# First head of a gated delta-rule attention kernel: inverse norms by Ln, Exp and a Newton step, smaller clearings, q/k stages joined, mix matrix loaded by v head

### Which function is being tuned?

```python
x = x + attn(cond(x, sets, weights), ...)          # cond: einsum('bct,bcd->bdt', x, weights[sets])
x = x + ffn(cond2(x, ..., adapters), W1, W2, W3)   # behind all heads

# attn, T = 32:
q, kk, v = split(silu(conv4(x @ W_qkv.T)))         # causal convolution with 4 taps
q, kk = l2norm(repeat(q, 2)), l2norm(repeat(kk, 2))
beta = sigmoid(x @ W_b.T)
decay = exp(-exp(A_log) * softplus(x @ W_a.T + dt_bias))
def step(state, inp):
    state = state * d_t
    delta = (v_t - k_t @ state) * b_t
    state = state + outer(k_t, delta)
    return state, q_t @ state
y = rmsnorm(o * silu(z)) * norm_w                  # z = x @ W_z.T, per head
out = y @ W_out.T
```

### Which lines change?

- The first head's norms: VectorE reads the squares, ScalarE takes Ln and then Exp with the scale -0.5, VectorE adds one Newton step in four operations, behind the gate sums. GpSimd's four power operations for that head are gone. The other heads keep theirs.
- `first_of` is cleared by VectorE instead of GpSimd, and of `mix` only the lower left quarter is cleared.
- The low half of the first v and z weights is formed on GpSimd within the steps of the solve instead of ahead of it. (A piece of the list below is a whole step; `BEFORE_STEPS` is 15 and the steps now begin at piece 10, so piece 27 is the eighteenth step.)
- Betas are stored before the sums of the decays. The exponential of the decays stands behind the second chunk of ScalarE's second q/k stage instead of the third.
- The second q/k stage (8 chunks) and the third (4) are one loop of 12, with a second buffer for the taps; the weights' high halves are formed within the loops.
- The mix matrix is loaded for v head 0 and then for v head 1, with a semaphore each for the first seven chunks.
- x of chunk 1 is loaded behind the gathered matrix, and ScalarE has one tiny operation ahead of its first wait.

```diff
--- before.py
+++ after.py
...
@@ -75,6 +77,7 @@
         wqk_hi = sb("wqk_hi", [P, 4, P], F32R)
         wqk_lo = sb("wqk_lo", [P, 4, P], F32R)
         taps_qk = sb("taps_qk", [P, 2, TAPS])
+        taps_next = sb("taps_next", [P, 2, TAPS])
         wvz_in = sb("wvz_in", [P, 8 * P + 8])
         wvz_hi = sb("wvz_hi", [P, 8, P], F32R)
         wvz_lo = sb("wvz_lo", [P, 8, P], F32R)
@@ -159,6 +163,8 @@
         wab_hi, wab_lo = (w[:, :, :].rearrange("p a b -> p (a b)")[:, 0:KH * 3 * AB].rearrange("p (k n) -> p k n", k=KH)
                           for w in (wvz_hi, wvz_lo))
         cond_banks = ((psA[:, :], psB[:, :]), (psT[:, :], psO[:, :]), (psW[:, 0:CH], psW[:, CH:2 * CH]))
+        AT_ONCE = NCH + AHEAD
+        taps_early = lambda w: taps_next if w >= 2 * NCH else taps_qk
         gate_banks = (psS[:, :], psW[:, 0:CH])
 
 
@@ -309,13 +316,12 @@
 
             sp.dma_start(idx[:, 0:1], itok_set).then_inc(ld_idx, 16)
             load_x(0)
-            load_x(1)
             sp.wait_ge(ld_gath, 16)
             sp.dma_start(gathered_d, gath).then_inc(st_gath, 16)
             sp.dma_start(wqk_in[:, :], w_qk[0]).then_inc(ld_wqk, 16)
             sp.wait_ge(st_gath, 16)
             sp.dma_start(cw, gathered_d.rearrange("(q b) (c d) -> (b c) q d", b=QB, d=T)).then_inc(ld_cw, 16)
-            for g in range(2, NCH):
+            for g in range(1, NCH):
                 load_x(g)
             for dst, src in ((ident[:, :], ident_in), (nw[:, :], norm_w), (gate_cols[:, :], gate_col)):
                 sp.dma_start(dst, src).then_inc(ld_const, 16)
@@ -360,25 +366,25 @@
 
             def load_mix(kk, q0, q1, loaded):
                 src = mix_d[kk].rearrange("(q b) v s t -> b v s q t", b=QB)
-                for b in range(QB):
-                    for v in range(NV):
+                for v in range(NV):
+                    for b in range(QB):
                         sp.dma_start(mixT[32 * b:32 * b + 32, v, q0:q1, 32 * b:32 * b + 32],
-                                     src[b, v, :, q0:q1]).then_inc(loaded, 16)
+                                     src[b, v, :, q0:q1]).then_inc(loaded[v], 16)
 
             def load_mix_parts(kk):
 
                 sp.wait_ge(st_mix, (kk + 1) * 16)
                 if kk:
                     sp.wait_ge(o_mm, kk * NU + 1 - NV)
-                load_mix(kk, 0, NQUAD - QC, ld_mix)
+                load_mix(kk, 0, NQUAD - QC, (ld_mix, ld_mix_second))
                 if kk:
                     sp.wait_ge(o_mm, kk * NU + 1)
-                load_mix(kk, NQUAD - QC, NQUAD, ld_mix_end)
+                load_mix(kk, NQUAD - QC, NQUAD, (ld_mix_end, ld_mix_end))
 
             def load_qk(n):
                 sp.wait_ge(wqk_ready, 2 * n)
-                if n > 3:
-                    sp.wait_ge(taps_set, 2 * (n - 3))
+                if n > 1:
+                    sp.wait_ge(taps_set, 2 * (n - 1))
                 sp.dma_start(wqk_in[:, :], w_qk[n]).then_inc(ld_wqk, 16)
 
             def load_vz(kk):
@@ -389,10 +395,10 @@
 
             products(0)
             load_prods(0)
+            sp.wait_ge(betas_act, 1)
+            store_gates(gates_d[NVH:2 * NVH], graw, NVH, st_betas)
             sp.wait_ge(g_cums, 2)
             store_gates(cums_d, gtmp, 0, st_cums)
-            sp.wait_ge(betas_act, 1)
-            store_gates(gates_d[NVH:2 * NVH], graw, NVH, st_betas)
             sp.wait_ge(st_cums, 32)
             load_decays(0)
             sp.wait_ge(st_betas, 32)
@@ -579,8 +585,13 @@
                         pool.wait_ge(st_mix, kk_ * 16)
 
 
-                return ([norms]
-                        + [lambda n=n: norm_powers(n) for n in range(N_POW)]
+                def first_norms():
+
+                    pool.wait_ge(root_step, 4)
+                    pool.sem_inc(solve_chain, 1 + N_POW)
+                    done[0] += 1 + N_POW
+
+                return (([norms] + [lambda n=n: norm_powers(n) for n in range(N_POW)] if kk else [first_norms])
                         + [lambda h=h: scale_q(h) for h in range(2)]
                         + [lambda f=f, h=h: f(h) for f in (decay_q, decay_k) for h in range(2)]
                         + [scales]
@@ -622,16 +633,15 @@
 
             first_parts = solve_parts(0, 1)
             for n, piece in enumerate(first_parts):
-                if n == 1 + N_POW + 2:
-                    vz_rest(0)
-                    pool.wait_ge(g_cums, 2)
-                    pool.memset(first_of, 0.0).then_inc(zero_mix, 1)
+                if n == 1 + 2:
                     pool.wait_ge(st_cums, 32)
-                    pool.memset(mix[:, :, :, :], 0.0)
+                    pool.memset(mix[:, :, TH:T, 0:TH], 0.0)
                     pool.wait_ge(st_betas, 32)
                     differences(0)
-                if n == BEFORE_STEPS + 6:
+                if n == BEFORE_STEPS - N_POW + 6:
                     qk_rest(2)
+                if n == BEFORE_STEPS - N_POW + 16:
+                    vz_rest(0)
                 piece()
             differences(1)
 
@@ -787,7 +797,9 @@
                         pe.wait_ge(cond_lo, NCH - 1 + w)
                     qk_proj(w, w % 2, (w - w0) * CH, first)
                 for w in range(w0, w0 + n_ch - 2):
-                    qk_proj(w + 2, w % 2, (w + 2 - w0) * CH, False)
+                    if w + 2 == 2 * NCH:
+                        pe.wait_ge(wqk_ready, 6)
+                    qk_proj(w + 2, w % 2, (w + 2) % NCH * CH, False)
                     prods_of(w, w % 2)
 
             def stage1_end(w0, n_ch, between=()):
@@ -880,7 +892,9 @@
                     if not (first and j == 0):
                         sums_of(s - 1)
                     if j == 0:
-                        pe.wait_ge(ld_mix, (i + 1) * (16 * QB * NV))
+                        pe.wait_ge(ld_mix, (i + 1) * (16 * QB))
+                    if j == 1:
+                        pe.wait_ge(ld_mix_second, (i + 1) * (16 * QB))
                     if j == NU - NV:
                         pe.wait_ge(ld_mix_end, (i + 1) * (16 * QB * NV))
                     apply_mix(s, v, c * CH)
@@ -899,14 +913,11 @@
             for g in range(3, NCH):
                 gates_of(g)
             pe.wait_ge(wqk_ready, 4)
-            stage1(NCH, NCH, False)
-            stage1_end(NCH, NCH)
-            pe.wait_ge(wqk_ready, 6)
-            stage1(2 * NCH, AHEAD, False)
+            stage1(NCH, AT_ONCE, False)
             pe.wait_ge(wvz_ready, 4)
             pe.wait_ge(q_conv, EARLY - 1)
             v_proj(0, 0, 0)
-            stage1_end(2 * NCH, AHEAD)
+            stage1_end(NCH, AT_ONCE)
             run_periods(pe, period)
 
             def hadamard(j):
@@ -1018,6 +1029,17 @@
                 act.activation(wqk_hi[:, :, :], wqk_in[:, 0:4 * P].rearrange("p (a b) -> p a b", a=4),
                                ACT.Copy).then_inc(wqk_high, 2)
 
+            def qk_weights_high(n):
+
+                act.wait_ge(ld_wqk, (n + 1) * 16)
+                act.wait_ge(k_mm, n * NCH)
+                act.activation(wqk_hi[:, :, :], wqk_in[:, 0:4 * P].rearrange("p (a b) -> p a b", a=4),
+                               ACT.Copy).then_inc(wqk_high, 2)
+
+            def copy_taps(dst):
+
+                return act.activation(dst[:, :, :], wqk_in[:, 4 * P:4 * P + 8].rearrange("p (a b) -> p a b", a=2), ACT.Copy)
+
             def taps_of_half(n, a):
 
                 act.wait_ge((q_conv, k_conv)[a], n * NCH)
@@ -1032,6 +1054,8 @@
                                wqk_in[:, KH * P * a:KH * P * (a + 1)].rearrange("p (a b) -> p a b", a=KH),
                                ACT.Copy).then_inc(wqk_high, 1)
 
+            act.wait_ge(consts_set, 1)
+            act.activation(small[:, 5:6], ones[:, :], ACT.Copy)
             act.wait_ge(zero_cw, 1)
             act.wait_ge(ld_cw, 16)
             for b in range(2, QB):
@@ -1061,6 +1085,13 @@
                 act.wait_ge(g_act, 2)
                 act.activation(gtmp, gtmp, ACT.Ln, bias=1.0).then_inc(g_act, 1)
 
+            def first_root():
+
+                act.wait_ge(norms_set, 2)
+                act.activation(inv_norm[:, :, :], norm_sq[:, :, :], ACT.Ln).then_inc(root_ln, 1)
+                act.wait_ge(root_ln, 1)
+                act.activation(inv_norm[:, :, :], inv_norm[:, :, :], ACT.Exp, scale=-0.5).then_inc(root_set, 1)
+
             def betas():
 
                 act.wait_ge(g_soft, 1)
@@ -1073,7 +1104,7 @@
                     if not first:
                         act.wait_ge(rd, w - 1)
                     act.activation(qk_conv[par][a], qk_banks[par][a][:, :], ACT.Copy,
-                                   scale=taps_qk[:, a, TAPS - 1:TAPS]).then_inc(tap, 1)
+                                   scale=taps_early(w)[:, a, TAPS - 1:TAPS]).then_inc(tap, 1)
 
             def silu_qk(w, par, first):
                 if not first:
@@ -1230,16 +1261,24 @@
                     slot(j)
 
             act.wait_ge(consts_set, 1)
-            stage1(0, NCH, True)
-            qk_high(1)
```

(51 more changed lines are left out.)

### Where does the old version spend its time?

How to read it: one execution, slowest core, us unless ns; L and a number is a source line. 1 busy time by engine, 2 the same in 40 slices (tenths; PEclk the granted TensorE clock), 3 DMA queues, 4 the chain that set the end, 5 groups by cost and what they waited for, 6 DMA issues and landing times.

```text
span 2481.5 us, 71195 instructions
## 1 busy us (share of the span) xinstructions
PE 2394.4 (96%) x29120; PEld 2046.1 (82%) x29120; DVE 1950.8 (79%) x3293; ACT 1419.8 (57%) x2772; POOL 1830.4 (74%) x1824
## 2 busy tenths in 40 slices
PE   6758999999999999999999999999999999999999
PEld 5547888888888888888888888888888888888888
DVE  5676988889898989898989898989898888742222
ACT  5745666666666666666666666656665544432232
POOL 2687998898888888888888888888888981432322
PEclk9879999999999999999999999999999999999999
DMA  4212112112121211121212121212111111000000
GB/s 128 59 40 56 50 40 62 26 49 41 50 41 50 41 50 39 49 41 50 41 49 41 50 41 49 41 50 40 46 30 54 31 33 65 1 9 17 8 17 17
DMA packets 238867, 105.03 MB, mean 42 GB/s; under 512 B 218080, under 2 KB 227040, under 8 KB 234080
## 3 DMA queue, kind: packets, MB, share of 16 engines
q1 hardware_dynamic: 170832, 83.13, 12.5%
q10 hardware_dynamic: 67584, 17.05, 3.0%
q0 software_dynamic: 144, 0.52, 0.1%
HBM read 61.08 MB, written 39.58 MB: 41 GB/s over the span
## 4 chain that ended last, share of the span: by engine, by line
PE 91%; DVE 4%; ACT 2%; DMA 1%; issue 1%; POOL 1%; SPq 0%; ACTq 0%; POOLq 0%; DVEq 0%
PE psW L849 14%; PE psA L724 14%; PE psB L724 14%; PE psS L724 12%; PE psO L839 11%; PE psT L820 4%; PE psW L923 4%; PE psR L830 3%; PE psR L772 3%; PE psA L923 2%; PE psB L923 2%; PE psR L923 2%; PE psS L923 2%; PE psR L778 1%; DVE conv L1348 1%
## 5 line engine op out<-in xcount | busy, mean ns | idle before, releaser
L1348 DVE SCALAR_TENSOR_TENSOR conv<-psA,taps_v,conv 128x496 f32<-128x496 f32 (+2 forms) x768 | 548.4, 714 | 18.5 <-ACT conv L1118 0.4
L1379 DVE SCALAR_TENSOR_TENSOR acc<-psW,rstd,acc 128x256 f32<-128x256 f32 x1024 | 424.4, 477 | 140.2 <-PE psW L849 120.8
L1348 DVE SCALAR_TENSOR_TENSOR conv_half<-psS,taps_qk,conv_half 128x496 f32<-128x496 f32 (+2 forms) x648 | 462.8, 714 | 15.2
L282 POOL TENSOR_TENSOR solve<-solve,step_tmp 128x62 f32<-128x62 f32 (+17 forms) x496 | 443.4, 894 | 38.9
L620 POOL TENSOR_TENSOR rstd<-ms,half 128x4 f32<-128x4 f32 x256 | 258.7, 1011 | 236.7 <-ACT ms L1153 236.5
L280 POOL TENSOR_TENSOR step_tmp<-solve 128x62 f32<-128x62 f32 (+17 forms) x496 | 409.6, 826 | 28.1
L849 PE MATMUL psW<-wo_hi,y_halves 128*128 128x256 f32 x2048 | 396.9, 292 | 1.9 <-DVE wo_lo L1395 1.5
L839 PE MATMUL psO<-mixbuf,vtok 128*128 128x128 f32 x2048 | 298.3, 289 | 30.2 <-DMA mixbuf<-mix_d 24.5
L849 PEld LDWEIGHTS psW<-wo_hi,y_halves 128*128 128x128 f32 x2048 | 314.0, 190 | 3.2 <-DVE wo_lo L1395 2.5
L849 PE MATMUL psW<-wo_lo,y_halves 128*128 128x256 f32 x1024 | 288.0, 281 | 0.0
L839 PEld LDWEIGHTS psO<-mixbuf,vtok 128*128 128x128 f32 x2048 | 249.5, 192 | 35.0 <-DMA mixbuf<-mix_d 25.0
(11 more groups left out here) (262 smaller groups left out, 5539.5 us busy)
## 6 DMA issues: line engine op xcount, KB each, us to landing
prods_d<-rows ACTq DMA_DIRECT2D x128, 130.0 KB, 2.9
solve<-prods_d SPq DMA_DIRECT2D x16, 1040.0 KB, 4.9
mix_d<-solve SPq DMA_DIRECT2D x16, 1024.0 KB, 3.9
mixbuf<-mix_d SPq DMA_DIRECT2D x128, 112.0 KB, 2.9
wvz_in<-in_w_vz SPq DMA_DIRECT2D x16, 516.0 KB, 4.1
wqk_in<-in_w_qk SPq DMA_DIRECT2D x16, 260.0 KB, 2.7
acc<-in_x SPq DMA_DIRECT2D x8, 512.0 KB, 6.4
wo_in<-in_w_o SPq DMA_DIRECT2D x16, 256.0 KB, 5.2
```

Of the source, the lines that this page charges most:

```text
L282: lambda: eng.tensor_tensor(rows_, rows_, tmp, ALU.subtract))
L1348: return dve.scalar_tensor_tensor(d, s, w[:, TAPS - 1 - j:TAPS - j], d, ALU.mult, ALU.add)
L1379: last = dve.scalar_tensor_tensor(acc[:, quad + q, :], psWv[:, q, :], rstd[:, par, q:q + 1], acc[:, quad + q, :], ALU.mult, ALU.add)
```

### How fast was the old version?

| what | us |
|---|---|
| median of 3 runs | 2483.21 |
| profiled execution, its own time | 2483.34 |
| span of its trace | 2481.5 |
| TensorE matmul busy | 2394.4 (96%) |
| VectorE, ScalarE, GpSimd busy | 1950.8, 1419.8, 1830.4 |
| TensorE busy from 160 to 180, from 180 to 200 | 8.12, 7.07 |
| TensorE busy from 200 to 220, from 220 to 240 | 18.19, 20.00 |
| GpSimd, low half of the first v and z weights (L468), at 98.70 | 2.38 |
| GpSimd, clearings of `first_of` (L628) at 101.02 and `mix` (L630) at 102.77 | 1.81, 1.80 |
| GpSimd, differences of the decays (L599, L610) at 104.53 | 2.92 and 1.90 |
| first use of the mix matrix on TensorE: wait for its load | 24.5 |

### What was predicted before the run?

TensorE was taken as busy without a gap from about 220 us, its beginning set by the first head's solve. 2483.2 - 2 (start) + 4.7 (solve) - 1 (loading) gave about 2484.9; predicted 2484.5 us, range 2476 to 2490.

### What happened to the run time?

About level: a run takes 0.17% more time than it did.

The changed kernel takes 2487.9 us (median of 15 runs, 2485.49 to 2490.04), the kernel before 2483.32 us beside it. The ratio is 1.0017, with a 95% interval of 1.0009 to 1.0024: 4.6 us slower, outside the noise and within 0.2% of equal. The traced executions have spans of 2487.0 and 2481.5 us.

The account below looks back on a forecast made before the run.

Parts of the forecast that it names:

- a weight split: In the first head's solve: VectorE's first v tile needs the split, so its share starts at 165.9 instead of 161.24, before the start's 2.
- the loading by v head: Mix matrix loads before the first product: four issues saved, about 2.4 us, but second head's products still late; under 1 us gained.
- Two terms that the forecast put at nothing: Main loop and feed-forward block: TensorE busy without a gap from about 220 us, so only when that begins can change.
- The start: Early prologue: ScalarE's first table load, 1.28 us, moved ahead and one x load out of the gather's way; 2 us gained.
- The norms: First head's norms: 15.04 us of powers go, but Newton steps stand behind gate sums and a clearing; near 97, as before.
- the wait for the exponential: Ahead of decay_q on GpSimd: differences end earlier, the exponential still waits in ScalarE's order; decay_q about 2 us sooner, at 113.7.
- The end of the solve: First head's solve on GpSimd and VectorE: 4.7 us later, less 2 for the start, so about 2.7 later.
- Joining the q/k stages: VectorE's q/k stage, through at about 156: merging only moves work that ends before the solve.

### Why was the prediction nearly right, and which terms it mis-sized?

The change made the kernel 4.6 us slower: 2487.9 against 2483.3 us, a ratio of 1.0017 (1.0009 to 1.0024). The forecast was 2484.5 us, no change beyond 0.2%, with a range of 2476 to 2490. It held, but leant on a sum that gave 1 to 2 us where 4.6 were measured. A product below is the eight matmuls that apply the mix matrix in one slot of the main loop.

**The main cause is that a weight split was moved from idle time into the solve.** The low half of the first v and z weights, 2.34 us on GpSimd, used to be formed ahead of the decays and now stands before the eighteenth step. VectorE helps with the solve, but in its program order one v tile comes first, and that tile needs the split weights. So VectorE, ready at 156.3, stood 2.68 us for the split and 2.60 us for the tile's matmuls and tap, and its share of the solve began at 164.77 instead of 161.24. With the split alone put back it began at 159.10, the last scaling of the solve came 4.41 us earlier, and the kernel took 2484.03 us, 3.9 us less, level with the kernel before (0.9991 to 1.0009). The forecast named this mechanism and put the start of VectorE's share at 165.9 less 2 for the start, 163.9.

**The term that fell was the loading by v head.** The forecast gave it a gain of 1 us. It does bring the first product forward, by the 2.4 us that the forecast gave for four issues: from the end of the store of the mix matrix the first product came 4.58 us later instead of 7.00. But the third came 25.18 us later instead of 24.73. It waits for an output that is gated and split in VectorE's order behind the addition of the first slot's result; that addition needs the scaling from GpSimd; and GpSimd is busy with the second head's norms, which wait for products loaded behind all 16 mix loads. So, counted from the store, TensorE only came to its pause 1.40 us earlier and was released 0.45 us later: the pause was 3.41 us instead of 1.56 us. After it the granted clock was 0.67 and 0.65 in the next two stretches of 5 us instead of 1.00: eight matmuls took 2.05 us instead of 1.13, and from 1.97 us late in the third slot the products went to 4.04 us late in the fourth. With the load order alone put back the pause was 0.48 us, the clock stayed at 1.00, the fourth product came 32.82 us after the store instead of 35.30, and the kernel took 2485.18 us, 2.7 us less. That difference is near what the times can resolve by themselves. The second pair says the same: with the split already back, putting the order back too took the time from 2484.03 to 2480.75 us. The Trainium skill, in "TensorE: Matmul & The Clock Gate", Part 1, says that "the default state is throttled, and activity releases the throttle"; the traces agree in that the first product, behind a wait of 19 to 25 us, took 2.04 to 2.08 us in all six and the third took 2.05 us behind the pauses of 3.41 and 4.07 us. The length of a pause alone did not settle the clock, as the last section shows.

**Two terms that the forecast put at nothing.** It took TensorE to be busy without a gap from 220 us on, so that only the start of that stretch could move. The traces show otherwise. From the fourth slot to the last the changed kernel gained 1.3 us back, and in the feed-forward block it lost 2.8 us. The block, whose program is the same, takes 239.24 us for six of its eight chunks of tokens in the kernel before and 241.71 to 241.73 us in the changed kernel and in each of the four with parts put back, so neither the split nor the load order nor the norms cause it. All five declare three new buffers (`norm_sq`, `norm_tmp`, `taps_next`) ahead of the weights' buffers, and these may lie at other addresses for it; that was not tried, and the cause of both terms stays open.

The sum, redone from the two traces: the store of the mix matrix 1.5 us later, the way from its end over the 16 issues to the load of the second head's products 1.0 us longer (9.91 us instead of 8.92), that load 0.6 us shorter, and 2.1 us at the lower clock make the 4.0 us of the fourth slot. Less 1.3 in the loop and plus 2.8 in the feed-forward block that is 5.5 us, the difference of the two spans; the medians lie 4.6 us apart, as the traced run of the changed kernel was 0.9 us above its median. The 1.0 us are not all the order's: with the new order and the split back the way took 9.85 us, and with the old order in three runs 9.20 to 9.52 us.

That the measured time fell inside the range is in part luck. The cost of the load order, where a gain stood, and the 1.5 us net of loop and feed-forward block were not foreseen, and the solve's end, 1.2 us less late than forecast, took part of them away.

**What held of the rest.**

- The start: the forecast gave 2 us; it was 1.45 us, the first matmul at 17.25 instead of 18.70. Taking ScalarE's 1.28 us table load off the path is nearly all of it.
- The norms: the forecast said that they would come no earlier, though 15.04 us of powers go. They became ready behind the gate sums and a clearing of 1.76 us on VectorE, and the scaling started at 96.93. With the powers put back, on top of the split and the load order, the kernel took 2480.64 us against 2480.75 with the new norms. The first and largest part of the change brought nothing that can be measured here.
- The smaller clearings and the missing split let the differences start 4.75 us earlier, and the wait for the exponential swallowed 2.31 us of that, since it has its place in ScalarE's order behind a convolution that VectorE now starts later. The forecast had decay_q 2 us earlier; it was 2.45.
- The end of the solve: forecast 2.7 us late, measured 1.53 us. VectorE's share was 15.7 us long instead of 17.7. GpSimd finished while the share was still running, and VectorE's small steps then were shorter.
- Joining the q/k stages: VectorE's stage ended at 156.3, as forecast (about 156), 2.2 us sooner than before. With split and load order put back this remainder of the change took 2480.75 us, ratio 0.9988 (0.9979 to 0.9997), 2.3 us less than the kernel before. In its trace the first matmul comes 1.54 us sooner and the mix matrix is stored 2.43 us sooner. How much of the other 0.9 us the joined stages bring was not tried on its own. The last slot then comes 4.90 us sooner, 1.4 us of that from the clock near 440 us (last section), and the feed-forward block gives 2.8 us back.

### What carries over to other kernels?

When work is moved on an engine to shorten its queue, look up who consumes it and what stands behind the consumer in that engine's order: here 2.34 us that had been free cost 3.9 us, because a helper of the critical work had to pass through the tile that needed it. Bringing one input forward is worth nothing while the next release comes from elsewhere; it only lengthens a pause, and a longer pause of TensorE can cost clock on top. Compare the two traces to their ends, and not by busy time alone: a stage whose program did not change lost 2.8 us here. And 15 us taken off an engine are worth nothing if the same result, made elsewhere, queues behind work that ends at the same time.

### What did the runs show of the hardware that was not expected?

- A pause of TensorE can cost clock behind it, and its length alone doesn't tell. Ahead of the third slot's product the pauses were 0, 0.48, 1.40 and 1.56 us in four of the six traces, and the granted clock behind them was 1.00. In the other two they were 3.41 and 4.07 us, and it was 0.67 and 0.65 in one and 0.72 in the 5 us from 210 in the other; in the changed kernel that cost 2.07 us. But near 440 us, at the change of heads, TensorE paused for 1.66 us in all six traces, in the kernel before and in the one with the load order back:

```profile
442.86 2.08 PE L839 MATMUL psO<-mixbuf,vtok 128*128 128x128 f32 x8 [1.66 <-ACT vtok L1137]
```

```profile
443.47 1.16 PE L851 MATMUL psO<-mixbuf,vtok 128*128 128x128 f32 x8 [1.66 <-ACT vtok L1168]
```

The eight matmuls took 1.16 us in the two traces of kernels with the new norms and the old load order (with the split back or not) and 1.61 to 2.08 us in the four others, though all six had idled for another 0.7 us some 2 us before. The next product came 9.70 us later in the kernel before and 8.29 us later with the load order back, so the clock cost 1.4 us there. Whether this goes with the kernel or with the single execution can't be told from one trace each.

- Ln followed by Exp cost a table load of 1.28 us between them, in ScalarE's timeline after:

```profile
85.58 0.24 ACT L1091 ACTIVATE inv_norm<-norm_sq 128x64 f32<-128x64 f32 x1
85.84 1.28 ACT L1093 ACT_TABLE_LOAD   x1
87.13 0.26 ACT L1093 ACTIVATE inv_norm<-inv_norm 128x64 f32<-128x64 f32 x1
```

The Trainium skill, in "ScalarE: Activation LUTs", section "Table sets: the hidden batching unit", lists a set that has both functions, so that Ln and then Exp would need one load only. Here there was a load between them; the measurement decides. It was off the critical path.

- VectorE's steps of the solve were shorter where GpSimd's had become small. The same step of 128x207 took 0.55 and 0.47 us in the kernel before, with GpSimd in its own steps, and 0.40 and 0.37 us after, when GpSimd was through its large ones. Whether GpSimd's work is the reason was not tried.
